# Layer 0's softmax made for two batches at once, and the table stage's statistics two pairs ahead

## The chip, the cores and the metric

The kernel runs on one core of one Trainium2 chip. The metric is the device time of one execution in microseconds (us). Of three executions of the kernel before the median is 2493.14 us, from 2478.44 to 2508.17. A core has five engines with queues of their own: TensorE (PE, with its weight loads as PEld), VectorE (DVE), ScalarE (ACT), GpSimd (POOL) and SyncE (SP). They meet only in semaphores.

## What is computed

Two layers of a graph network over 50000 nodes and 50000 edges, 128 features, all float32. The edges are sorted by target node. Layer 0 is an attention with four heads, layer 1 a linear message pass:

```python
h = jnp.maximum(_layernorm(x, axis=-1), 0.0)
# layer 0, with h as x; H = 4 heads of C = 32
q, k, v = (x @ Wq + bq), (x @ Wk + bk), (x @ Wv + bv)      # each reshaped to (n, H, C)
alpha = jnp.einsum('ehc,ehc->eh', q[dst], k[src]) / math.sqrt(C)
amax = jax.ops.segment_max(alpha, dst, num_segments=n)
ea = jnp.exp(alpha - amax[dst])
denom = jax.ops.segment_sum(ea, dst, num_segments=n)
alpha = ea / (denom[dst] + 1e-16)
out = jax.ops.segment_sum(v[src] * alpha[:, :, None], dst, num_segments=n)
x = x + out + (h @ Wskip + bskip)
# layer 1, again after layernorm and relu
send = h1[senders] + (edge_features @ We + We_bias)        # times the in-degree of the receiver
x = x + h_self + jax.ops.segment_sum(send, receivers, num_nodes)
```

## The kernel before

It has three stages. The **table stage** (0 to 360 us on the profile's clock) makes a table `kv_rows` in HBM: for each node its key and value, 256 numbers. 40 blocks of 1250 nodes (PB) are handled in 20 pairs. SyncE loads x; VectorE makes the layernorm statistics (`table_stats`, L763) and 14 small steps on them (`table_stat_step`, L734 to L756, the last is L747); ScalarE applies them with a relu (L1362); TensorE turns the result (L1530), ScalarE copies it (L1370), TensorE projects it to key and value (L1541); VectorE adds the offset (`table_rows`, L782) into one of two slots, and SyncE stores it. On VectorE the statistics of a pair stand among the rows of the pair before. Small side jobs (a search for each tile's first edge, the splitting of biases) stand between pairs.

**Layer 0** (360 to 1421 us) handles 50 batches (BATCHES) of 10 tiles (B) of 100 nodes (NODES); each tile sees a window of 128 edges (WIN). For a batch k:

- GpSimd issues ten indirect DMAs, `gathers(k)` (L680), which fetch the keys and values of the tile's edges into one of four slots of `kvs`. Batch k waits until batch k-4's values have been weighed (semaphore A.vw).
- TensorE: `turn_h` (L1601), `project_q` with one bias matmul a group (L1613) and one matmul a tile (L1617), `turn_member` (L1626), `gather_q` (L1638: each edge gets its node's q), `turn_alpha` (L1645), `turn_weights` (L1649), `skip` (L1658, L1663) and `aggregate` (L1671). Groups g = 0, 1, 2 are four, four and two tiles (FOURS).
- ScalarE: relus (L1394), copies out of TensorE's banks (`copy_h` L1401, `copy_q` L1408, `copy_member` L1416), the exponential (L1422).
- VectorE: `members` (L998: which edge belongs to which node), `scores` (L1010: q times k), `head_sums` (L1018), eight `soft_step`s on 40 rows (10 tiles x 4 heads, L1033 to L1052), `weigh` (L1058: values times weights into `vw`), `finish` (L1070: adds the node's x), and the statistics for layer 1 (`x1_stats` L1084 and `x1_stat_step`).
- SyncE loads x (`nodes`), the rows that mark segments (`segments`) and stores two batches at a time (`store`).

The softmax runs along the edges of the window, so its rows are (tile, head). Each engine's program has a `step0(k)`, which mixes batches k+1, k and k-1; its order is written by hand, and an engine's queue goes strictly in this order. Buffers: hnT three slots, q and memberT two, member three, kvs four; banks 0 to 2 for the front, 3 and 4 for gather_q, 5 for alpha and weights, 6 and 7 for skip and aggregate. The evac semaphore counts ScalarE's eight copies of a batch, the item semaphore TensorE's eight groups.

**Layer 1** (1431 to 2489 us) gathers again and aggregates; its code stays.

## Time and profile before

| | |
|---|---|
| median of three executions | 2493.14 us |
| the profiled execution | 2491.43 us |
| its span | 2489.7 us |
| TensorE busy | 1745.0 us (70%) |
| VectorE busy | 1352.4 us (54%) |
| ScalarE busy | 1015.7 us (41%) |
| GpSimd busy | 984.6 us (40%) |
| DMA | 303.47 MB, 122 GB/s on average |

The span is the time from the first to the last instruction in the trace, so 1.7 us of the execution lie around it. No engine is busy all the time, so shares alone do not say what bounds a stage. In a row of a timeline the first number is the start in us from the span's start, the second the time from the start of the first to the end of the last instruction of the row, and the brackets hold the idle time of the engine before it with what ended it; "remote" is a release whose sender the profile does not resolve.

### The profile page before, as it was taken

The numbers are of one execution on the slowest core, as the hardware profiler recorded it, in microseconds if no ns is written. First come the engines' busy times: TensorE is split into PE (matmuls) and PEld (weight loads), VectorE is DVE, ScalarE is ACT, GpSimd is POOL, SyncE is SP. The second block draws the span as 40 slices with busy tenths as digits, with TensorE's granted clock in tenths as the row PEclk, the third lists the DMA queues.
The fourth block names the chain that finished last, engine by engine and source line by source line (L and its number), as shares of the span: only waits on it lengthen the run. The fifth ranks groups of instructions, "written<-read, shape, count | busy, mean of one in ns | idle before, by whom it ended". The sixth has DMA issues, their size and how long they took to land.

```text
span 2489.7 us, 36544 instructions
## 1 busy us (share of the span) xinstructions
PE 1745.0 (70%) x12117; PEld 1602.2 (64%) x12118; DVE 1352.4 (54%) x3855; ACT 1015.7 (41%) x2472; POOL 984.6 (40%) x1021
## 2 busy tenths in 40 slices
...
GB/s 177 243 199 260 247 190 110 103 113 124 108 125 113 125 111 124 119 119 118 127 121 102 53 100 76 98 100 101 99 98 101 99 110 109 101 98 99 100 99 56
DMA packets 162175, 303.47 MB, mean 122 GB/s; under 512 B 104024, under 2 KB 107514, under 8 KB 156985
## 3 DMA queue, kind: packets, MB, share of 16 engines
...
q8 instruction: 100, 1.64, 0.3%
...
## 4 chain that ended last, share of the span: by engine, by line
PE 46%; issue 19%; DVE 14%; another core or an unknown queue 12%; ACT 5%; DMA 2%; SPq 1%; DVEq 0%; ACTq 0%
PE ps_b L1617 6%; PE ps_b L1738 5%; PE ps_b L1740 5%; PE ps_b L1739 5%; PE ps_b L1724 5%; PE ps_b L1638 4%; PE ps_b L1713 3%; DVE sb_kv L782 3%; PE ps_b L1613 2%; PE ps_b L1626 2%; DVE sb_st L763 2%; PE ps_b L1541 2%; PE ps_b L1723 2%; ACT sb_q L1362 2%
## 5 line engine op out<-in xcount | busy, mean ns | idle before, releaser
L680 POOL DMA_INDIRECT sb_kv<-kv_rows,sb_src_all x500 | 499.8, 1000 | 756.8 <-DVE sb_vw L1058 357.6
L707 POOL DMA_INDIRECT sb_kv<-x_rows,sb_src_all x500 | 472.0, 944 | 580.5 <-ACT sb_vw L1469 370.7
L1466 ACT ACTIVATE sb_hn<-sb_xn 100x128 f32<-100x128 f32 x500 | 241.8, 484 | 649.1 <-remote 314.2
L1738 PE MATMUL ps_b<-sb_w,sb_hT 128*100 128x128 f32 x1000 | 240.1, 327 | 166.5 <-issue 94.2
L1738 PEld LDWEIGHTS ps_b<-sb_w,sb_hT 128*100 128x100 f32 x1000 | 171.3, 207 | 180.3 <-issue 99.6
L1179 DVE COPY sb_hT<-ps_b 128x400 f32<-128x400 f32 x250 | 142.6, 571 | 244.8 <-remote 119.5
L1740 PE MATMUL ps_b<-sb_weaug,sb_memberT 66*100 66x128 f32 x1000 | 230.0, 316 | 19.5 <-issue 19.3
L1724 PE MATMUL ps_b<-sb_member,sb_vw 128*128 128x100 f32 x1000 | 201.2, 301 | 55.4 <-issue 55.4
L1469 ACT ACTIVATE sb_vw<-sb_kv 128x128 f32<-128x128 f32 x500 | 239.3, 479 | 0.0
L1613 PE MATMUL ps_b<-sb_bsplit,sb_ones_b 128*100 128x512 bf16 x150 | 74.5, 496 | 234.3 <-issue 163.9
L1394 ACT ACTIVATE sb_hn<-sb_xn,sb_nstat 100x128 f32<-100x128 f32 x500 | 231.2, 495 | 15.9 <-DMA sb_xn<-in_x 15.9
L1739 PE MATMUL ps_b<-sb_w,sb_hT 128*100 128x128 f32 x1000 | 230.0, 317 | 7.1 <-issue 7.1
L1541 PE MATMUL ps_b<-sb_w,sb_memberT 128*125 128x256 f32 x800 | 212.3, 408 | 13.0 <-DVE sb_kv L782 13.0
L1724 PEld LDWEIGHTS ps_b<-sb_member,sb_vw 128*128 128x128 f32 x1000 | 176.6, 218 | 56.6 <-issue 56.6
L1197 DVE TENSOR_TENSOR sb_xo<-ps_b,sb_xn 100x512 f32<-100x512 f32 x150 | 89.8, 599 | 202.8 <-PE ps_b L1740 97.8
L1617 PE MATMUL ps_b<-sb_w,sb_hT 128*100 128x128 f32 x1000 | 196.2, 357 | 0.0
L1617 PEld LDWEIGHTS ps_b<-sb_w,sb_hT 128*100 128x100 f32 x1000 | 187.6, 239 | 12.0
L1010 DVE TENSOR_TENSOR sb_prod<-ps_b,sb_kv 128x512 f32<-128x512 f32 x150 | 89.6, 597 | 184.1 <-remote 107.5
L1740 PEld LDWEIGHTS ps_b<-sb_weaug,sb_memberT 66*100 66x100 f32 x1000 | 172.3, 203 | 20.7 <-issue 20.7
L1613 PEld LDWEIGHTS ps_b<-sb_bsplit,sb_ones_b 128*100 128x100 bf16 x150 | 23.7, 158 | 247.9 <-issue 172.6
L1401 ACT COPY sb_hT<-ps_b 128x500 f32<-128x500 f32 x100 | 56.7, 576 | 309.1 <-remote 279.2
L1739 PEld LDWEIGHTS ps_b<-sb_w,sb_hT 128*100 128x100 f32 x1000 | 173.6, 205 | 6.6 <-issue 6.6
...
## 6 DMA issues: line engine op xcount, KB each, us to landing
...
sb_kv<-in_edge_attr SPq DMA_DIRECT2D x500, 32.0 KB
...
sb_kv<-kv_rows,sb_src_all POOLq DMA_INDIRECT x500
```

The costliest lines, as they stand in the source:

```text
L680: pool.indirect_dma_start(out=kvs[:, k % 4, t, :], out_offset=None, in_=kv_rows, in_offset=bass.IndirectOffsetOnAxis(ap=src_all[:, n:n + 1 ...
L707: pool.indirect_dma_start(out=xs1[:, k % 4, t, :], out_offset=None, in_=x1, in_offset=bass.IndirectOffsetOnAxis(ap=src_all[:, n:n + 1], ax ...
L1394: nc.scalar.activation(hn[:, t, :], xn[:, k % 5, t, :], ACT.Relu, scale=nstat[:, n, 0:1], bias=nstat[:, n, 1:2]).then_inc(A.relu, 1)
L1466: nc.scalar.activation(hn1[:, t, :], xn1[:, k % 4, t, 0:D], ACT.Relu, scale=xn1[:, k % 4, t, D:D + 1], bias=xn1[:, k % 4, t, D + 1:XW]).th ...
L1469: nc.scalar.activation(hs1[:, t, :], xs1[:, k % 4, t, 0:D], ACT.Relu, scale=xs1[:, k % 4, t, D:D + 1], bias=xs1[:, k % 4, t, D + 1:XW]).th ...
L1541: ins = nc.tensor.matmul(banks[2 + n % 4][0:ROWS, (t % 2) * 2 * D:(t % 2 + 1) * 2 * D], hpT[:, (3 * b + g) % 4, (t - first) * ROWS:(t - fi ...
L1613: nc.tensor.matmul(ps[0:NODES, 0:(last - first) * D].rearrange("n (t c) -> n t c", c=D), ones_b[:, 0:NODES], bsplit[:, 0:D].unsqueeze(1).t ...
L1617: ins = nc.tensor.matmul(ps[0:NODES, (t - first) * D:(t - first + 1) * D], hnT[:, k % 3, t, :], w0[:, 0, :], start=False, stop=t == last - 1)
L1724: ins = nc.tensor.matmul(banks[n % 2][:, at + NODES:at + 2 * NODES], hs1[:, t, :], member[:, (k + 2) % 3, t, :], start=True, stop=True)
L1738: nc.tensor.matmul(to, haT[:, s, t % 2, 0, :], w1[:, 0:D], start=True, stop=False)
L1739: nc.tensor.matmul(to, haT[:, s, t % 2, 1, :], w1[:, D:2 * D], start=False, stop=False)
L1740: ins = nc.tensor.matmul(to, aeT[:, (2 * k + t // 5) % 4, t % 5, :], weaug[0:EW + 1, 0:D], start=False, stop=True)
```

## The change

In the table stage VectorE makes the statistics of two pairs before the first rows, and from then on those of pair m+2 among the rows of pair m. The rows of keys and values have three slots in place of two. TensorE waits only for the four weights, and VectorE's first rows only for the two offsets; the splitting of biases moves from after pair 0 to after pair 3, and other small jobs by two to three blocks.

Layer 0 goes by pairs of batches (DUOS = 25). The softmax of batches 2p and 2p+1 is made at once on 80 rows (TWO): one turn of alpha, one set of eight steps, one exponential, one turn of the weights. The weighed values are written over the keys in `kvs`; the freed buffer is the fourth slot of member. Therefore the gathers of batch k wait for the aggregates of batch k-4 (A.agg), and members of batch k for those of batch k-4. The offset of q is the 101st row of q, and memberT has ones there, put there by two DMAs; the bias matmuls of project_q are gone, and gather_q contracts over 101 rows.

```diff
+        def kvp(b):
+            n = b % KV_SLOTS
+            return kvp_low[:, n, :, :] if n < 2 else kvp_high
...
             for j, w in enumerate((Wq, Wk, Wv, Ws)):
-                sp.dma_start(w0[:, j, :], w).then_inc(const_load, 16)
+                sp.dma_start(w0[:, j, :], w).then_inc(w0_load, 16)
             for j, b in enumerate((bk, bv)):
-                sp.dma_start(kvb[:, j * D:(j + 1) * D], b.partition_broadcast(128)).then_inc(const_load, 16)
+                sp.dma_start(kvb[:, j * D:(j + 1) * D], b.partition_broadcast(128)).then_inc(kvb_load, 16)
...
+                if k == 3:
+                    sp.wait_ge(P.stored[2], 32 * 13)
...
-            def segments(k):
-                wait(sp, A.soft, N_SOFT * (k - 1))
-                if k == 0:
+            def segments(p):
+                wait(sp, A.soft, N_SOFT * (p - 1))
+                if p == 0:
                     sp.wait_ge(seg_out, 16)
-                rows = seg_rows[B * k:B * (k + 1), :].unsqueeze(1).to_broadcast([B, HEADS, SEG])
-                sp.dma_start(segk[:, k % 2, :], rows).then_inc(A.seg[k % 2], 16)
+                rows = seg_rows[2 * B * p:2 * B * (p + 1), :].unsqueeze(1).to_broadcast([2 * B, HEADS, SEG])
+                sp.dma_start(segk[:, p % 2, :], rows).then_inc(A.seg[p % 2], 16)
...
+            sp.wait_ge(P.hT, 3 * PB)
+            sp.dma_start(q_raw[NODES:NODES + 1, :].rearrange("o (n c) -> o n c", c=D),
+                         bqb[:].unsqueeze(1).to_broadcast([1, 2 * B, D])).then_inc(rows_set, 16)
+            sp.wait_ge(P.kv, 5 * PB)
+            sp.dma_start(mT_raw[NODES:NODES + 1, :].rearrange("o (n c) -> o n c", c=D),
+                         ones[0:1, :].unsqueeze(1).to_broadcast([1, 2 * B, D])).then_inc(rows_set, 16)
...
             def gathers(k):
-                wait(pool, A.vw, k - 3)
+                wait(pool, A.agg, 3 * (k - 3))
...
-            for p in range(2):
-                pool.wait_ge(P.stored[p], 32 * (PB // 2))
+            for p in range(KV_SLOTS):
+                pool.wait_ge(P.stored[p], 32 * (14 if p == 0 else 13))
...
-                    dve.wait_ge(const_load, 16 * 15)
+                    dve.wait_ge(kvb_load, 16 * 2)
...
+                ahead = m + 2 < PAIRS
+                for b in range(2):
+                    for j in range(5):
                         table_rows(2 * m + b, j)
+                        if ahead and b == 0:
+                            table_stats(2 * m + 4 + j // 3, (0, 4, 8, 2, 6)[j], (4, 8, B, 6, B)[j])
+                            if j == 2:
+                                table_stats(2 * m + 5, 0, 2)
+                        if ahead and b == 1:
+                            for n in range(STAT_STEPS * j // 5, STAT_STEPS * (j + 1) // 5):
+                                table_stat_step(m + 2, n)
+
+            for m in range(2):
+                table_stats(2 * m, 0, B)
+                table_stats(2 * m + 1, 0, B)
+                for n in range(STAT_STEPS):
+                    table_stat_step(m, n)
+            for m in range(PAIRS):
+                table_pair(m)
...
-                wait(dve, A.agg, 3 * (k - 2))
-                dve.tensor_tensor(member[:, k % 3, first:last, :],
+                wait(dve, A.agg, 3 * (k - 3))
+                dve.tensor_tensor(member0(k)[:, first:last, :],
...
-                wait(dve, A.aT, k)
-                dve.tensor_reduce(alpha[:], prod.rearrange("e t (h c) -> e (t h) c", h=HEADS), AX_X, ALU.add
+                wait(dve, A.aT, k // 2)
...
             def weigh(k):
-                dve.wait_ge(A.wT, k + 1)
-                wait(dve, A.agg, 3 * k)
-                dve.tensor_tensor(vw.rearrange("e t (h c) -> e (t h) c", h=HEADS),
+                dve.wait_ge(A.wT, k // 2 + 1)
+                dve.wait_ge(A.prod, 3 * (k + 1))
+                weights = banks[5][:, BH * (k % 2):BH * (k % 2 + 1)]
+                dve.tensor_tensor(kvs[:, k % 4, :, 0:D].rearrange("e t (h c) -> e t h c", h=HEADS),
                                   kvs[:, k % 4, :, D:2 * D].rearrange("e t (h c) -> e t h c", h=HEADS),
-                                  banks[5][:, 0:BH].rearrange("e (t h) -> e t h", h=HEADS).unsqueeze(3)
+                                  weights.rearrange("e (t h) -> e t h", h=HEADS).unsqueeze(3)
                                   .to_broadcast([128, B, HEADS, CH]), ALU.mult).then_inc(A.vw, 1)
 
             def finish(k, g):
...
+            def second_scores(p):
+                k = 2 * p + 1
...
+            def weighed_sums(p):
+                k = 2 * p
+                nxt = real(k + 2)
+                weigh(k)
+                weigh(k + 1)
...
-                if real(k - 1):
-                    exps(k - 1)
...
+                if real(k) and k % 2 == 1:
+                    exps(k // 2)
...
             pe.wait_ge(const_made, 8)
-            pe.wait_ge(const_load, 16 * 15)
+            pe.wait_ge(w0_load, 16 * 4)
...
-                nc.tensor.matmul(ps[0:NODES, 0:(last - first) * D].rearrange("n (t c) -> n t c", c=D),
-                                 ones_b[:, 0:NODES], bsplit[:, 0:D].unsqueeze(1).to_broadcast([128, last - first, D]),
-                                 start=True, stop=False)
                 for t in range(first, last):
                     ins = nc.tensor.matmul(ps[0:NODES, (t - first) * D:(t - first + 1) * D], hnT[:, k % 3, t, :],
-                                           w0[:, 0, :], start=False, stop=t == last - 1)
+                                           w0[:, 0, :], start=True, stop=True)
                 ins.then_inc(A.item, 1)
...
+            def turn_alpha(p):
+                pe.wait_ge(A.alpha, 2 * (p + 1))
+                wait(pe, A.vw, 2 * p)
+                nc.tensor.transpose(banks[5][0:TWO, 0:WIN], alpha[:], ident[:]).then_inc(A.aT, 1)
+
+            def turn_weights(p):
+                pe.wait_ge(A.soft, N_SOFT * (p + 1))
...
-                    ins = nc.tensor.matmul(ps[0:NODES, (t - first) * D:(t - first + 1) * D], member[:, k % 3, t, :],
-                                           vw[:, t, :], start=False, stop=t == last - 1)
+                    ins = nc.tensor.matmul(ps[0:NODES, (t - first) * D:(t - first + 1) * D], member0(k)[:, t, :],
+                                           kvs[:, k % 4, t, 0:D], start=False, stop=t == last - 1)
...
+            def second_scores(p):
+                k = 2 * p + 1
+                nxt = real(k + 1)
+                gather_q(k, 2)
...
+            def weighed_sums(p):
+                k = 2 * p
+                nxt = real(k + 2)
+                aggregate(k, 0)
+                aggregate(k, 1)
+                skip(k, 2)
+                aggregate(k, 2)
```

TensorE in the middle of layer 0, with `ps_b` its banks, `sb_member` the membership tiles and `sb_w`, `sb_hT` the weights and the turned h. Before, from a turn of the weights to the turn of the next batch's h:

```order
L1649 MATMUL ps_b<-sb_ident,sb_wr 128x40
L1658 MATMUL ps_b<-sb_bsplit,sb_ones_b 100x512
L1663 MATMUL ps_b<-sb_w,sb_hT 100x128 x4
L1658 MATMUL ps_b<-sb_bsplit,sb_ones_b 100x512
L1663 MATMUL ps_b<-sb_w,sb_hT 100x128 x4
L1671 MATMUL ps_b<-sb_vw,sb_member 100x128 x8
L1658 MATMUL ps_b<-sb_bsplit,sb_ones_b 100x256
L1663 MATMUL ps_b<-sb_w,sb_hT 100x128 x2
L1671 MATMUL ps_b<-sb_vw,sb_member 100x128 x2
L1645 MATMUL ps_b<-sb_ident,sb_alpha 40x128
L1626 MATMUL ps_b<-sb_ident,sb_member 100x128 x6
L1638 MATMUL ps_b<-sb_q,sb_memberT 128x128 x8
```

Here one batch's skips and aggregates stand whole between the two turns on bank 5. Of the change, from a turn of the weights on (L1703 is aggregate, L1634 turn_h, L1670 gather_q, L1690 and L1695 skip, L1647 project_q):

```order
L1681 MATMUL ps_b<-sb_ident,sb_wr 128x80
L1703 MATMUL ps_b<-sb_kv,sb_member 100x128 x8
L1690 MATMUL ps_b<-sb_bsplit,sb_ones_b 100x256
L1695 MATMUL ps_b<-sb_w,sb_hT 100x128 x2
L1703 MATMUL ps_b<-sb_kv,sb_member 100x128 x2
L1690 MATMUL ps_b<-sb_bsplit,sb_ones_b 100x512
L1695 MATMUL ps_b<-sb_w,sb_hT 100x128 x4
L1703 MATMUL ps_b<-sb_kv,sb_member 100x128 x4
L1634 MATMUL ps_b<-sb_ident,sb_hn 128x100 x10
L1670 MATMUL ps_b<-sb_q,sb_memberT 128x128 x2
L1690 MATMUL ps_b<-sb_bsplit,sb_ones_b 100x512
L1695 MATMUL ps_b<-sb_w,sb_hT 100x128 x4
```

The aggregates of one batch stood between the turn of its weights and the turn of the next alpha. Now the aggregates of two batches follow one turn of the weights, the second batch's mixed with the turn of h and the last gather_q of later batches, and the next turn of alpha (L1677) comes after another batch's projection.

VectorE in layer 0, from the softmax's fourth step on; `sb_prod` are q times k, `sb_wr` the weights, `sb_xo` the layer's output. Before:

```order
L1042 SCALAR_TENSOR_TENSOR sb_fsum<-sb_segk,sb_er 40x128
L1044 SCALAR_TENSOR_TENSOR sb_tot<-sb_segk,sb_fsum 40x128
L1047 TENSOR_SCALAR sb_tot_e<-sb_tot 40x128
L1049 RECIPROCAL sb_rtot<-sb_tot_e 40x128
L1052 TENSOR_TENSOR sb_wr<-sb_er,sb_rtot 40x128
L1010 TENSOR_TENSOR sb_prod<-ps_b,sb_kv 128x256
L1058 TENSOR_TENSOR sb_vw<-sb_kv,ps_b 128x1280
L1018 TENSOR_REDUCE sb_alpha<-sb_prod 128x40
L998 TENSOR_TENSOR sb_member<-sb_drel_all,sb_iota 128x600
L1070 TENSOR_TENSOR sb_xo<-ps_b,sb_xn 100x4x128 x2
L1084 BN_STATS sb_st<-sb_xo 100x6 x8
L1070 TENSOR_TENSOR sb_xo<-ps_b,sb_xn 100x2x128
```

Here one weighing follows the last softmax step, and the head sums of the next batch follow it. Of the change, from the last softmax step on (L1069 that step, L779 the last statistics step of layer 1, L1076 weigh, L1088 finish, L1102 statistics, L1027 scores, L1035 head sums):

```order
L1069 TENSOR_TENSOR sb_wr<-sb_er,sb_rtot 80x128
L779 SCALAR_TENSOR_TENSOR sb_xo<-sb_ssum,sb_xo 100x20
L1076 TENSOR_TENSOR sb_kv<-sb_kv,ps_b 128x10x128 x2
L1088 TENSOR_TENSOR sb_xo<-ps_b,sb_xn 100x4x128 x2
L1102 BN_STATS sb_st<-sb_xo 100x6 x8
L1088 TENSOR_TENSOR sb_xo<-ps_b,sb_xn 100x2x128
L1102 BN_STATS sb_st<-sb_xo 100x6 x2
L1027 TENSOR_TENSOR sb_prod<-ps_b,sb_kv 128x512 x2
L1088 TENSOR_TENSOR sb_xo<-ps_b,sb_xn 100x4x128
L1027 TENSOR_TENSOR sb_prod<-ps_b,sb_kv 128x256
L1035 TENSOR_REDUCE sb_alpha<-sb_prod 128x40
L1088 TENSOR_TENSOR sb_xo<-ps_b,sb_xn 100x4x128
```

One weighing stood behind each softmax; now two stand behind one, and they write `sb_kv`. The finishes of the first batch follow, and those of the second are mixed with the scores of the batch after.

VectorE at the start of a pair in the table stage, `sb_kvb` the offsets, `sb_st` the statistics. Before:

```order
L782 TENSOR_TENSOR sb_kv<-ps_b,sb_kvb 125x512 x3
L818 CAST sb_st_i<-ps_b 8x125
L763 BN_STATS sb_st<-sb_kv 125x6 x10
L782 TENSOR_TENSOR sb_kv<-ps_b,sb_kvb 125x512
L763 BN_STATS sb_st<-sb_kv 125x6 x5
L782 TENSOR_TENSOR sb_kv<-ps_b,sb_kvb 125x512
L763 BN_STATS sb_st<-sb_kv 125x6 x5
L782 TENSOR_TENSOR sb_kv<-ps_b,sb_kvb 125x512
L734 TENSOR_TENSOR sb_ssum<-sb_st 125x20
L735 TENSOR_TENSOR sb_sdif<-sb_st 125x20
```

Here all ten statistics of a block stand ahead of the pair's first rows. Of the change (L795 statistics, L814 rows, L766 the first of the 14 steps):

```order
L795 BN_STATS sb_st<-sb_kv 125x6 x4
L814 TENSOR_TENSOR sb_xn<-ps_b,sb_kvb 125x512
L795 BN_STATS sb_st<-sb_kv 125x6 x4
L814 TENSOR_TENSOR sb_xn<-ps_b,sb_kvb 125x512
L795 BN_STATS sb_st<-sb_kv 125x6 x4
L814 TENSOR_TENSOR sb_xn<-ps_b,sb_kvb 125x512
L795 BN_STATS sb_st<-sb_kv 125x6 x4
L814 TENSOR_TENSOR sb_xn<-ps_b,sb_kvb 125x512
L795 BN_STATS sb_st<-sb_kv 125x6 x4
L814 TENSOR_TENSOR sb_kv<-ps_b,sb_kvb 125x512
L766 TENSOR_TENSOR sb_ssum<-sb_st 125x20
```

The statistics of the next pair stood ahead of the first rows and between them, now those of the pair after next stand in groups of four behind each row.

## Rows read from the trace of the kernel before

**Rows 1.** Stretches: us, busy PE PEld DVE ACT POOL (x instructions), PEclk, DMA share, GB/s.
```profile
0.00:360.00 360.00, 258.25 (x1217) 204.35 (x1218) 280.08 (x1030) 215.21 (x522) 12.68 (x21) 0.92 0.73 220
...
187.00:249.00 62.00, 48.71 (x240) 38.80 (x240) 49.87 (x190) 42.58 (x105) 0.00 (x0) 0.94 0.84 260
...
368.00:420.00 52.00, 11.06 (x51) 9.36 (x51) 0.00 (x0) 10.23 (x24) 37.85 (x40) 0.53 0.53 153
...
996.00:1058.00 62.00, 44.60 (x324) 41.19 (x324) 41.06 (x119) 23.89 (x57) 30.16 (x31) 0.86 0.41 119
```

**Rows 2.** Waits of the table stage, 0 to 360 us: total, times, longest.
```profile
ACT sb_q L1362 <- DVE sb_pstat L747: 72.5, 19, 5.9
...
PE ps_b L1530 <- DMA sb_berow<-in_L_gnn_We_bias: 22.7, 1, 22.7
...
DVE sb_st L763 <- DMA sb_kv<-in_x: 5.4, 2, 3.2
```

**Rows 3.** Timeline of VectorE, last rows of the table.
```profile
358.86 0.69 DVE L782 TENSOR_TENSOR sb_kv<-ps_b,sb_kvb 125x512 f32<-125x512 f32 x1 [0.17 <-PE ps_b L1541]
```

**Rows 4.** Timeline of GpSimd: last of forty gathers, first after it, one burst.
```profile
417.38 0.95 POOL L680 DMA_INDIRECT sb_kv<-kv_rows,sb_src_all  x1 [0.30 <-issue]
...
443.53 0.94 POOL L680 DMA_INDIRECT sb_kv<-kv_rows,sb_src_all  x1 [25.20 <-DVE sb_vw L1058]
...
946.76 0.95 POOL L680 DMA_INDIRECT sb_kv<-kv_rows,sb_src_all  x1 [4.93 <-DVE sb_vw L1058]
...
958.45 0.95 POOL L680 DMA_INDIRECT sb_kv<-kv_rows,sb_src_all  x1 [0.30 <-issue]
```

**Rows 5.** Timeline of TensorE around the burst of 946.8 us.
```profile
952.80 1.02 PE L1601 MATMUL ps_b<-sb_ident,sb_hn 100*128 100x100 f32 x10
...
961.71 0.67 PE L1613 MATMUL ps_b<-sb_bsplit,sb_ones_b 128*100 128x512 bf16 x1 [7.88 <-ACT sb_hT L1401]
...
965.16 1.24 PE L1617 MATMUL ps_b<-sb_w,sb_hT 128*100 128x128 f32 x8
...
969.71 1.91 PE L1671 MATMUL ps_b<-sb_vw,sb_member 128*100 128x128 f32 x16
```

**Rows 6.** Timeline of ScalarE, the copy of h behind that burst.
```profile
961.08 1.05 ACT L1401 COPY sb_hT<-ps_b 128x500 f32<-128x500 f32 x2 [8.40 <-remote]
```

**Rows 7.** Timeline of VectorE, scores inside that burst.
```profile
956.83 0.69 DVE L1010 TENSOR_TENSOR sb_prod<-ps_b,sb_kv 128x512 f32<-128x512 f32 x1 [1.70 <-remote]
```

**Rows 8.** Waits of layer 0, 440 to 1360 us: total, times, longest.
```profile
POOL sb_kv L680 <- DVE sb_vw L1058: 357.6, 46, 25.2
...
ACT sb_hT L1401 <- remote: 270.8, 74, 8.4
```

**Rows 9.** Timeline of TensorE in layer 0's first burst.
```profile
381.73 0.68 PE L1626 MATMUL ps_b<-sb_ident,sb_member 128*100 128x128 f32 x4
```

**Rows 10.** Timeline of ScalarE: copies of membership tiles in and after it.
```profile
403.54 0.59 ACT L1416 COPY sb_memberT<-ps_b 100x512 f32<-100x512 f32 x1 [8.82 <-remote]
...
424.72 0.36 ACT L1416 COPY sb_memberT<-ps_b 100x256 f32<-100x256 f32 x1
```

**Rows 11.** Timeline of ScalarE after the last gathers: copies of h.
```profile
1365.75 1.05 ACT L1401 COPY sb_hT<-ps_b 128x500 f32<-128x500 f32 x2 [8.44 <-remote]
...
1381.64 1.05 ACT L1401 COPY sb_hT<-ps_b 128x500 f32<-128x500 f32 x2 [0.80 <-PE ps_b L1601]
```

**Rows 12.** Groups of instructions, 560 to 1060 us: busy, mean ns, idle before.
```profile
L1613 PE MATMUL ps_b<-sb_bsplit,sb_ones_b 128*100 128x512 bf16 (+1 forms) x74 | 36.8, 498 | 122.2 <-issue 83.6 <-ACT sb_hT L1401 35.1 <-ACT sb_q L1408 3.0
...
L1049 DVE RECIPROCAL sb_rtot<-sb_tot_e 40x128 f32<-40x128 f32 x25 | 23.6, 944 | 0.4
...
L1036 DVE TENSOR_TENSOR_SCAN sb_smax<-sb_segk,sb_fmax 40x128 f32<-40x128 f32 x25 | 10.4, 416 | 0.4
```

**Rows 13.** Timeline of VectorE: first weighing and last finish of layer 0.
```profile
441.77 1.49 DVE L1058 TENSOR_TENSOR sb_vw<-sb_kv,ps_b 128x1280 f32<-128x1280 f32 x1 [0.16 <-PE ps_b L1649]
...
1420.50 0.41 DVE L1070 TENSOR_TENSOR sb_xo<-ps_b,sb_xn 100x256 f32<-100x256 f32 x1
```

More of the change, by code:

```diff
@@ L22 @@
 BH = B * HEADS
+TWO = 2 * BH
+DUOS = BATCHES // 2
 GROUP = B * NODES
@@ L35 @@
 X_SLOTS = 6
+KV_SLOTS = 3
 PAIRS = PB // 2
```

360 lines of the change are left out of this document (185 added, 175 removed).

## The prediction

> **What bounds the kernel now.** I read the table of stretches first, then the waits of each stage, then the order of time around one wait. The span is 2489.7 us and the profiled execution took 2491.4, 1.7 below the median of 2493.1; the sum is made against 2491.4. The change touches two of three stages: the key and value table (0 to 360 us) and layer 0 (360 to 1421). Layer 1 (1431 to 2489) keeps its code.
>
> In the table stage four resources stand side by side. The 62 us from 187 hold four pairs of blocks, so one pair takes 15.5 us; in it VectorE is busy 49.9/4 = 12.5 us, TensorE 12.2, ScalarE 10.6, and the DMA engines 0.84 of 15.5, or 13.0 [rows 1]. Nothing fills 15.5. The waits name what stretches it: ScalarE's relus wait 72.5 us in 19 waits, one a pair, for L747, the last step of the statistics that VectorE makes one pair ahead [rows 2]. At the start TensorE waits 22.7 us for the last constant [rows 2]. VectorE's last rows of the table (L782) end at 359.6 [rows 3].
>
> In layer 0 the order of time says more than busy shares. A batch issues 10 gathers, 1.25 us apart (0.95 each and 0.30 between), so a burst of 12.7 us; the reader is to see that TensorE's results are reported late while GpSimd issues them. At 952.8 TensorE turns ten tiles of h in 1.02 us; ScalarE, idle 8.4 us, copies them at 961.1, and TensorE stands idle 7.9 us for that copy [rows 5, 6]. The burst ran from 946.8 to 959.4: the release is 14.3 us after its start and 1.7 after its end [rows 4, 6]. In between only single reports pass, as the one that VectorE takes at 956.8 [rows 7]. The profile calls the releaser "remote", so no busy engine explains it. It repeats: 74 such waits make 270.8 us, and the gathers themselves wait 357.6 us in 46 waits for the weighed values (L1058) [rows 8]. At layer 0's start 40 gathers run in one piece for 50 us, to 418.3 [rows 1, 4]: TensorE has turned a group of membership tiles by 382.4 [rows 9], and ScalarE copies it at 403.5 only; after the last gather the copies come at once (424.7) [rows 10]. Without gathers the copy of h recurs after 15.9 us (1365.75 to 1381.64) [rows 11]; with them 25 batches take 946.76 - 443.53 = 503.2 us, 20.1 each [rows 4]. So layer 0's beat is burst, late release, rest of the batch, and not an engine's work: TensorE is busy 44.6 of 62 us [rows 1].
>
> **The change, part by part.** *Table stage, a gain.* Statistics two pairs ahead take L747 off the path of the relus; a third output slot takes off the small waits for stores; TensorE starts with the four weights. The bound is then VectorE. Its busy time in 0 to 360 is 280.1 us, none of it removed [rows 1]; with 5.4 us of waits for the first loads [rows 2] it can end no earlier than 286. DMA (13.0 a pair) and TensorE (12.2) lie within half a microsecond of VectorE's 12.5, so they will take turns in being late. I add 1 us a pair, 20 in all, chosen between 0 and the 3.0 lost today: 286 + 20 = 306, and 2 more for the two pairs of statistics that now stand before the first rows: 308. Gain 360 - 308 = 52 us, with bounds of 40 (2 us a pair lost) and 70 (nearly none). Moving the bias splitting and the head search costs nothing: they only change places on VectorE and are in the 280.1.
>
> *Layer 0, what is removed.* Three bias matmuls (L1613) of the q projection per batch; 74 of them take 36.8 us in 25 batches [rows 12]: at most 1.5 us a batch, and 0 where TensorE waits anyway. One softmax set in each pair: four scans of 0.42, the reciprocal of 0.94, and three short steps that I estimate at half a scan to two thirds of one, 0.8 together, make 3.4 us of VectorE a pair, if 80 rows cost what 40 do (the elements per row stay 128) [rows 12]. If 80 rows cost double, nothing is gained. One exponential, one turn of alpha and one of the weights go too, each shorter than a scan, beside the chain. The two DMAs for the constant rows lie before the first gather_q, which waits at the start of the burst in any case.
>
> *Layer 0, what is added.* Gathers of batch k now wait for the aggregates of batch k-4, not for its weighing. And with the softmax made once for both batches of a pair, both weighings and all six aggregates follow each other. So the releases of two bursts come close together, once a pair. Behind them, in GpSimd's queue, stand only gathers; but the whole of TensorE's chain waits on the reports that come late in a burst.
>
> Walk of a pair from T, the third aggregate of batch 2p. Burst A runs from T to T + 12.7. TensorE has the aggregates of 2p+1 mixed with turns and projections, about 7 us of work. Today reports are usual in the first microseconds of a burst and scarce until its release at 14.3 [rows 4, 6, 7]. If the last aggregate of 2p+1 is reported only with that release, burst B runs from T + 14.6 to 27.3 and its release is at 28.9. The turn of alpha for the next pair falls in B and is reported at its end. Then follow, by the four tiles in 1.08 us (965.16 to 966.24) and eight in 1.9 [rows 5]: one projection and a half (1.6), the turns (1.2, half a projection's passes), two skips (2.2) and two gather_q groups (1.9), 7 us in all; the turn of the weights 0.3; two weighings of 1.49 [rows 13], of which one precedes the aggregates; and three aggregates with a skip, 2.7. Sum 28.9 + 7 + 0.3 + 1.5 + 2.7 = 40.4, and 41 with a few semaphore steps. Today's pair is 40.3. So the late windows are as many as before and the saved work lies beside them.
>
> Layer 0's sum: from the release, which I put at 424.5, to the last finish at 1420.9 it is 996.4 now [rows 10, 13]. After: the first weighing came 17.3 after the release [rows 10, 13]; with 1.5 for weighing, 2.7 for aggregates and 4.0 for a second batch's scores and head sums, 25.5 to the first pair's third aggregate; then 23 pairs with bursts, P each; the last pair without gathers, 2 x 15.9 less 3 of bias matmuls, 29; and 11 for the other batch's aggregates, finishes and their statistics. 65.5 + 23 P; with P = 41 it is 1008.5, a loss of 12. Total: 2491.4 - 52 + 12 = **2451 us**. P between 40 and 42 gives 2428 to 2474.
>
> A rule of the Trainium skill speaks against reading a stall into the gathers at all: "SBUF — State Buffer", section "Who interferes with whom", says that DMA never contends with a compute engine and that PE and ACT never wait on anyone. The row shows TensorE idle 7.9 us with its operand's input finished [rows 5, 6], so the measurement would decide, unless the cause is another one that only coincides with bursts; that case is among the rivals.
>
> **Rivals.** (1) *The bursts join*: slower. If the last aggregate of 2p+1 is reported before T + 12.7, GpSimd issues 20 gathers in one piece, 25.3 us, and reports are scarce from 5 us on, as in the startup burst with its long gaps [rows 9, 10]. Release is at 25.3 + 1.6 = 26.9, and nothing of the chain is done by then, so from there it is what the startup's release showed: 17.3 us to the weighing [rows 10, 13], and 1.9 for the aggregates [rows 5]. P = 46: layer 0 takes 65.5 + 1058 = 1123.5, 127 more; 2491.4 - 52 + 127 = 2566. The point that decides: whether the report of one semaphore comes just before or after the end of burst A. For it: TensorE has only 7 us of work before that aggregate. Against it: its last steps wait for VectorE's finishes and ScalarE's copies, each another report.
>
> (2) *The bias matmuls and the softmax do come off the path.* If some reports pass early enough that the chain under burst B is done at its end, P = 40.3 - 2.5 = 37.8 (half of the 3.0 of bias work, and 1.0 of the softmax's 3.4). Layer 0: 65.5 + 869.4 = 934.9, 61.5 less: 2378. For it: before, the chain stood behind one release per batch, and now only one of two carries it. Against: alpha's turn comes late in the order.
>
> (3) *The stall is no matter of gathers.* Then what recurs is the pair without them, 31.8 less 3: P = 28.8, layer 0 728, and 2491.4 - 52 - 268 = 2171. This is the case in which the State Buffer page's rule holds. Against it stand 46 bursts with the release at their end and none without.
>
> (4) *The table stage does not gain*: stores, not statistics, hold it, at 260 GB/s [rows 1]. With case 1's layer 0, 2491.4 + 12 = 2503. Against: the DMA engines are idle 16% there.
>
> **How the numbers follow.** Chances: forecast 0.38; bursts join 0.31; chain shortened 0.24; no table gain 0.04; no matter of gathers 0.03. Measurements of this kernel tell 1%, 25 us, from no change: faster is below 2468, slower above 2518. The forecast's own range is 2410 (gain of 70, P = 40) to 2486 (40, P = 42); about 0.27 of its 0.38 lies below 2468 and 0.11 within 1%. Faster 0.27 + 0.24 + 0.03 = 0.54; same 0.11 + 0.04 = 0.15; slower 0.31. The range for 8 in 10 runs from just below the shortened chain, 2370, to the joined bursts, 2565; the sides left out are case 3 and the worse half of case 1's rival.
>
> **What would show it.** Table stage: no wait of relus for the last statistics step, VectorE's share near 0.9, last rows near 308 on the profile's clock. Layer 0: gathers come in bursts of 20 with a gap of about 2 us (forecast) or none (rival 1); distance between pairs 41, 46 or 38; copies of h wait on "remote" about twice 8 us a pair (forecast), once over 15 (rival 1), hardly (rival 3). Softmax steps on 80 rows at 0.42 us a scan and 0.94 the reciprocal. Wrong would be the forecast if layer 1 moved too, or if VectorE's steps on 80 rows took twice as long.

## The result, and the profile after

The changed kernel takes 2508.0 us (median of 21), the one before 2490.6 (median of 21): a ratio of 1.0061, 95% interval 1.0039 to 1.0083. The forecast was 2451, 1.6% faster; the change made it 0.6% slower. The profiled execution's span is 2508.4 us against 2489.7, so 18.7 us have to be found.

Stretches of the changed kernel (us from the span's start), with the columns of [rows 1]: the table stage, four and a half pairs in it, one pair of layer 0, and layer 1.

```profile
0.00:314.00 314.00, 247.10 (x1217) 196.50 (x1218) 278.49 (x1028) 215.57 (x522) 12.67 (x21) 0.96 0.82 253
187.00:249.00 62.00, 54.12 (x275) 42.76 (x274) 55.96 (x215) 48.48 (x119) 0.00 (x0) 0.97 0.92 292
799.00:843.00 44.00, 30.32 (x218) 27.50 (x217) 24.55 (x70) 15.33 (x37) 19.97 (x21) 0.84 0.38 110
1455.00:2508.00 1053.00, 739.43 (x5498) 706.64 (x5496) 403.17 (x990) 402.32 (x1000) 471.34 (x500) 0.81 0.41 97
```

VectorE's busy time in the table stage is 278.5 us as before (280.1), but the stage is over at 314 us instead of 360: VectorE is busy 56.0 of 62 us, where it was 49.9. Layer 1 takes what it took: from its first gather to the end 1053.9 us, and 1054.2 before. The ends of the stages, on VectorE (last rows of the table) and on GpSimd (first gather of layer 0, first of layer 1):

```profile
313.55 0.69 DVE L814 TENSOR_TENSOR sb_kv<-ps_b,sb_kvb 125x512 f32<-125x512 f32 x1 [0.17 <-PE ps_b L1574]
```

```profile
323.18 0.97 POOL L712 DMA_INDIRECT sb_kv<-kv_rows,sb_src_all  x1 [214.95 <-DMA kv_rows<-sb_kv]
```

```profile
1454.48 0.94 POOL L739 DMA_INDIRECT sb_kv<-x_rows,sb_src_all  x1 [58.39 <-SPq L658]
```

The kernel before had 358.86 [rows 3], 368.58 and 1435.47. So the table stage gives 45 us, and layer 0, from first gather to first gather, takes 1131.3 us where it took 1066.9: it costs 64. The sum is +19.

In the table stage the 19 waits of the relus for the last statistics step, 72.5 us [rows 2], are gone; only the very first, 14.0 us (15.1 before), is left. The largest sum of waits left is

```profile
ACT sb_memberT L1403 <- PE ps_b L1563: 81.6, 87, 6.3
```

Layer 0's waits, 405 to 1380 us (total, times, longest):

```profile
POOL sb_kv L712 <- PE ps_b L1703: 389.5, 23, 32.9
ACT sb_q L1441 <- remote: 238.4, 26, 10.5
...
ACT sb_hT L1434 <- remote: 119.4, 25, 6.9
...
DVE sb_kv L1076 <- PE ps_b L1681: 83.6, 22, 5.1
...
POOL sb_kv L712 <- remote: 55.1, 22, 2.7
```

The 270.8 us of copies of h waiting on "remote" [rows 8] have become 238.4 of copies of q and 119.4 of copies of h, in 26 and 25 waits: two late windows a pair, of 9.2 and 4.8 us on average where the forecast had twice 8. One pair in the timeline of GpSimd, from the first gather of burst A to the next pair's:

```profile
798.06 0.94 POOL L712 DMA_INDIRECT sb_kv<-kv_rows,sb_src_all  x1 [17.25 <-PE ps_b L1703]
...
809.30 0.95 POOL L712 DMA_INDIRECT sb_kv<-kv_rows,sb_src_all  x1 [0.30 <-issue]
812.75 0.94 POOL L712 DMA_INDIRECT sb_kv<-kv_rows,sb_src_all  x1 [2.50 <-remote]
...
824.55 0.95 POOL L712 DMA_INDIRECT sb_kv<-kv_rows,sb_src_all  x1 [0.30 <-issue]
841.24 0.94 POOL L712 DMA_INDIRECT sb_kv<-kv_rows,sb_src_all  x1 [15.75 <-PE ps_b L1703]
```

Burst A ends at 810.25, GpSimd waits 2.50 us for a late report, burst B runs to 825.5. ScalarE and TensorE in the same pair:

```profile
812.32 0.58 ACT L1441 COPY sb_q<-ps_b 100x512 f32<-100x512 f32 x1 [10.46 <-remote]
...
824.47 0.57 ACT L1434 COPY sb_hT<-ps_b 128x500 f32<-128x500 f32 x1 [6.13 <-remote]
827.29 0.57 ACT L1434 COPY sb_hT<-ps_b 128x500 f32<-128x500 f32 x1 [2.24 <-PE ps_b L1647]
```

```profile
825.10 2.03 PE L1647 MATMUL ps_b<-sb_w,sb_hT 128*100 128x128 f32 x8 [5.16 <-issue]
...
827.92 2.03 PE L1647 MATMUL ps_b<-sb_w,sb_hT 128*100 128x128 f32 x8 [0.58 <-ACT sb_hT L1434]
829.74 1.06 PE L1656 MATMUL ps_b<-sb_ident,sb_member 128*100 128x128 f32 x4
...
831.17 1.00 PE L1656 MATMUL ps_b<-sb_ident,sb_member 128*100 128x128 f32 x6
...
835.97 0.23 PE L1681 MATMUL ps_b<-sb_ident,sb_wr 80*128 80x80 f32 x1
837.78 0.46 PE L1703 MATMUL ps_b<-sb_kv,sb_member 128*100 128x128 f32 x2 [1.58 <-DVE sb_kv L1076]
```

The copy of q comes 2.1 us after the end of A, the first copy of h 1 us before the end of B, the second 1.8 us after it. Both halves of h had been turned by 819.94. TensorE starts again at 825.10 and turns the weights (L1681) 10.9 us later, at 835.97. Up to about 831 its granted clock is 0.50, the lower of its two levels, after 5.16 us without work:

```profile
825.00:830.00 5.00, 4.32 (x19) 3.88 (x20) 2.06 (x8) 2.27 (x7) 0.49 (x1) 0.50 0.18 49
832.00:834.00 2.00, 2.00 (x19) 1.90 (x18) 1.35 (x5) 2.00 (x7) 0.00 (x0) 1.00 0.04 8
```

Eight passes take 2.03 us there, and 1.04 at the full clock:

```profile
832.22 1.04 PE L1695 MATMUL ps_b<-sb_w,sb_hT 128*100 128x128 f32 x8
```

The kernel before shows the same behind its release: after 7.88 us without work [rows 5] the clock is 0.50, and eight passes take 1.92.

```profile
961.00:963.00 2.00, 1.29 (x5) 1.16 (x6) 0.25 (x1) 1.64 (x4) 0.00 (x0) 0.50 0.00 0
```

```profile
962.17 1.92 PE L1617 MATMUL ps_b<-sb_w,sb_hT 128*100 128x128 f32 x8
```

VectorE had the changed kernel's weights ready at 833.2:

```profile
827.42 0.42 DVE L1050 TENSOR_TENSOR_SCAN sb_fmax<-sb_segk,ps_b 80x128 f32<-80x128 f32 x1 [3.90 <-PE ps_b L1677]
...
831.97 0.95 DVE L1066 RECIPROCAL sb_rtot<-sb_tot_e 80x128 f32<-80x128 f32 x1
...
832.96 0.29 DVE L1069 TENSOR_TENSOR sb_wr<-sb_er,sb_rtot 80x128 f32<-80x128 f32 x1
...
836.24 2.88 DVE L1076 TENSOR_TENSOR sb_kv<-sb_kv,ps_b 128x1280 f32<-128x1280 f32 x2 [2.89 <-PE ps_b L1681]
```

### The profile page after: what moved, and what is told of

Read it like the earlier page. It is cut to its first block, busy times and chain, and to the rows that moved or that the text cites. A ratio compares the mean times of both kernels' runs of the same rounds, so it can differ in the third digit from the quotient of the medians.

```text
span 2508.4 us, 35796 instructions
## 1 busy us (share of the span) xinstructions
PE 1750.2 (70%) x11917; PEld 1591.1 (63%) x11918; DVE 1277.9 (51%) x3655; ACT 1002.9 (40%) x2447; POOL 972.3 (39%) x1021
## 3 DMA queue, kind: packets, MB, share of 16 engines
q1 hardware_dynamic: 120901, 201.21, 27.9%
## 4 chain that ended last, share of the span: by engine, by line
PE 46%; another core or an unknown queue 25%; issue 10%; DVE 9%; ACT 7%; DMA 2%; SPq 0%; ACTq 0%; DVEq 0%
PE ps_b L1806 5%; PE ps_b L1808 5%; PE ps_b L1807 4%; PE ps_b L1792 4%; PE ps_b L1670 4%; PE ps_b L1703 4%; PE ps_b L1647 3%; PE ps_b L1695 3%; PE ps_b L1574 3%; PE ps_b L1781 3%; PE ps_b L1656 3%; ACT sb_hn L1427 2%; PE ps_b L1634 2%; PE ps_b L1791 2%
## 5 line engine op out<-in xcount | busy, mean ns | idle before, releaser
L712 POOL DMA_INDIRECT sb_kv<-kv_rows,sb_src_all x500 | 487.8, 976 | 800.0 <-PE ps_b L1703 389.5
L1806 PE MATMUL ps_b<-sb_w,sb_hT 128*100 128x128 f32 x1000 | 240.1, 328 | 179.2 <-issue 105.3
L1647 PE MATMUL ps_b<-sb_w,sb_hT 128*100 128x128 f32 x1000 | 186.1, 345 | 207.6 <-ACT sb_q L1441 101.7
L1647 PEld LDWEIGHTS ps_b<-sb_w,sb_hT 128*100 128x100 f32 x1000 | 157.7, 219 | 229.6 <-ACT sb_q L1441 108.6
L1806 PEld LDWEIGHTS ps_b<-sb_w,sb_hT 128*100 128x100 f32 x1000 | 171.7, 207 | 193.1 <-issue 111.0
L1807 PE MATMUL ps_b<-sb_w,sb_hT 128*100 128x128 f32 x1000 | 231.4, 318 | 10.8 <-issue 10.8
L1441 ACT COPY sb_q<-ps_b 100x512 f32<-100x512 f32 x150 | 76.0, 506 | 284.3 <-remote 261.9
L1808 PEld LDWEIGHTS ps_b<-sb_weaug,sb_memberT 66*100 66x100 f32 x1000 | 172.5, 204 | 20.4 <-issue 20.2
L1027 DVE TENSOR_TENSOR sb_prod<-ps_b,sb_kv 128x512 f32<-128x512 f32 x150 | 87.5, 598 | 187.8 <-remote 83.9
L1574 PEld LDWEIGHTS ps_b<-sb_w,sb_memberT 128*125 128x125 f32 x800 | 147.0, 197 | 55.6 <-issue 29.0
L1670 PE MATMUL ps_b<-sb_q,sb_memberT 101*128 101x128 f32 x1000 | 157.3, 315 | 32.5 <-issue 17.9
```

The source lines that it names most:

```text
L712: pool.indirect_dma_start(out=kvs[:, k % 4, t, :], out_offset=None, in_=kv_rows, in_offset=bass.IndirectOffsetOnAxis(ap=src_all[:, n:n + 1 ...
L1574: ins = nc.tensor.matmul(banks[2 + n % 4][0:ROWS, (t % 2) * 2 * D:(t % 2 + 1) * 2 * D], hpT[:, (3 * b + g) % 4, (t - first) * ROWS:(t - fi ...
L1647: ins = nc.tensor.matmul(ps[0:NODES, (t - first) * D:(t - first + 1) * D], hnT[:, k % 3, t, :], w0[:, 0, :], start=True, stop=True)
L1670: ins = nc.tensor.matmul(banks[3 + a % 2][:, (t - first) * D:(t - first + 1) * D], memberT[:, k % 2, t, :], qsb[:, k % 2, t, :], start=Tru ...
L1806: nc.tensor.matmul(to, haT[:, s, t % 2, 0, :], w1[:, 0:D], start=True, stop=False)
L1807: nc.tensor.matmul(to, haT[:, s, t % 2, 1, :], w1[:, D:2 * D], start=False, stop=False)
```

## The experiments

The kernel before was timed beside them on the same chip: 2489 us for e1 to e4, 2496 for e5 to e8 and 2487 for e9 to e12 (both on a second chip), and 2584 for e13 to e15 on a third; a ratio below is to the kernel before on the same chip. e1, e7, e8, e9, e11, e12 and e15 are medians of four executions, the others have one each. The layer 0 period below is the mean distance of the softmax's reciprocals between 500 and 1150 us, for a pair of batches; it is 40.4 before and 43.9 after.

**e1, the table stage alone.** Layer 0 of the kernel before.

> The kernel before with the change's table stage alone (statistics two pairs ahead, third slot for rows, early start, moved side jobs); layer 0 as before. If the parts add up, the table ends at 314 us on the profile's clock as in the changed kernel, layer 0 keeps 20.2 us a batch, and the time is 2491 - 45 = 2446 us. If the earlier end of the table is paid back in layer 0 (the stores of the last rows collide with the first gathers), layer 0 is longer than its 1066.9 us from first gather to first gather of layer 1, and the time stays above 2470 us.

2441.6 us, ratio 0.9812 (0.9795 to 0.9829), period 40.6. The parts add up: the table stage is worth 48 us (2489.2 - 2441.6), and layer 0's new order costs 66 (2508.0 - 2441.6).

**e2, e3, e5: what makes the reports late.** Each starts from the changed kernel; these are the lines that matter.

```diff
 # e2
-                for t in range(B):
+                for t in range(B if k < 4 else 1):
 # e3, on SyncE
+            def plain_loads(k):
+                wait(sp, A.agg, 3 * (k - 3))
+                for t in range(B):
+                    n = (B * k + t) % 390
+                    sp.dma_start(kvs[:, k % 4, t, :], kv_rows[WIN * n:WIN * (n + 1), :]).then_inc(A.kvp[k % 4], 16)
...
-            for k in range(BATCHES):
+            for k in range(4):
                 gathers(k)
 # e5: e3, and on GpSimd
+            for k in range(4, BATCHES):
+                wait(pool, A.agg, 3 * (k - 3))
+                for t in range(3 * B):
+                    pool.iota(kvb[:], pattern=[[1, 2 * D]], base=0, channel_multiplier=0,
+                              allow_small_or_imprecise_dtypes=True).then_inc(A.idle, 1)
+                    pool.wait_ge(A.idle, 3 * B * (k - 4) + t + 1)
```

> The changed kernel, but from batch 4 on only the first tile of a batch is gathered; nine tiles keep stale keys and values, so the output is not the reference's. Theory of late reports (TensorE's reports come late while GpSimd issues gathers): both late windows go, the pair falls from 43.8 us to some 30, and the time to 2508 - 22 x 14 = 2200 us. Theory of the order (what stands between the turns of alpha and of the weights on TensorE sets the pair): the pair stays near 40 us and the time above 2400.

> The changed kernel, but from batch 4 on SyncE loads the same number of bytes (ten times 128 rows of 1 KB) from consecutive rows of the table by plain DMAs into the same slots, behind the same aggregates; GpSimd issues nothing, and the output is not the reference's. If late reports come from GpSimd's issuing, the pair is as short as with few gathers, some 30 us, 2200 us in all. If they come from the traffic into the slots of kvs, the pair stays at 40 us or more and the time near 2500.

> The kernel with plain loads by SyncE, and GpSimd now makes 30 iotas of 128x256 in place of each batch's ten gathers, behind the same aggregates, into a buffer that nobody reads; the output is not the reference's for the reason of the plain loads. If any work on GpSimd delays TensorE's reports, the pair is 40 us or more again and the time near 2500 us. If only the issuing of indirect DMAs does, the pair stays at 27.6 us and the time within 1% of 2138.

2139.6, 2138.1 and 2146.2 us, each with a period of 27.9. Stretches of e3 and of e5, columns as above:

```profile
500.00:1050.00 550.00, 483.40 (x4084) 451.48 (x4082) 455.59 (x1278) 302.97 (x731) 0.00 (x0) 0.99 0.56 173
```

```profile
500.00:1050.00 550.00, 483.46 (x4082) 451.32 (x4081) 457.58 (x1275) 304.34 (x734) 408.16 (x1182) 0.99 0.56 173
```

The same bytes (at 173 GB/s, where the pair above moved 110) without GpSimd's indirect DMAs leave TensorE busy 88% at a granted clock of 0.99; 408 us of iotas on GpSimd change nothing. So neither that many bytes nor work on GpSimd delays TensorE's reports, but the indirect DMAs that GpSimd issues do. What in them does it is open: the plain loads differ in the engine that issues, in the kind of DMA and in reading consecutive rows, and plain DMAs issued by GpSimd were not tried. Nor do the traces tell whether TensorE sends late or the others see it late.

Rival 3 falls with it. The Trainium skill's page "SBUF — State Buffer", section "Who interferes with whom", says that TensorE and ScalarE never wait on anyone. It speaks of ports, and no run here shows a wait for a port; but taken as the prediction's third rival took it, as a rule against any stall by gathers, it does not hold here: the waits are for semaphores, 270.8 us of ScalarE's alone [rows 8].

**e4, bursts joined.**

```diff
-                wait(pool, A.agg, 3 * (k - 3))
+                wait(pool, A.agg, 3 * (k - k % 2 - 2))
```

> The changed kernel, but the gathers of both batches of a pair wait for the aggregates of the second one, so that 20 gathers run in one piece, 25 us. By the prediction's rival the release comes 1.6 us after the end, and the rest of the chain behind it: the pair is 46 us or longer (it also starts some 9 us later after the first batch's aggregates), 2508 + 23 x 2.3 = 2560 us at least. If it does not matter whether the bursts touch, the pair stays at 43.8 us and the time within 1% of 2508.

2637.0 us, period 49.6, and the softmax's first step waits up to 18.5 us (two of its waits):

```profile
740.01 0.42 DVE L1050 TENSOR_TENSOR_SCAN sb_fmax<-sb_segk,ps_b 80x128 f32<-80x128 f32 x1 [18.45 <-remote]
...
786.05 0.42 DVE L1050 TENSOR_TENSOR_SCAN sb_fmax<-sb_segk,ps_b 80x128 f32<-80x128 f32 x1 [13.62 <-issue]
```

So 20 gathers in one piece are dearer, 129 us against the change's own order. Part of it can be the later start: here burst A, too, waits for the second batch's aggregates, which the rival did not have, and no run separates the two.

**e6, single batches with plain loads.**

> The table stage of the change with layer 0 as before (one batch at a time), and plain loads by SyncE in place of the gathers from batch 4 on, behind the same weighings; the output is not the reference's. It tells what the order by pairs is worth where no reports come late. If the pair order is the better one by itself, as meant, this takes longer than the 2138 us of the changed kernel with plain loads: 15.9 us a batch, 31.8 a pair, so 2138 + 23 x 4.2 = 2235 us. If the pair order is the worse one in any case, it takes less than 2138.

2119.7 us, 13.4 a batch (26.8 a pair, 27.9 by pairs). With prompt reports the order by pairs is the slower one, by 18 us between these single executions and by 1.1 us a pair in the traces, though it has dropped the bias matmuls and half of the softmax's steps. The stretch of e6, and two waits of e3:

```profile
500.00:1050.00 550.00, 511.86 (x4331) 477.70 (x4332) 533.93 (x1489) 311.50 (x744) 0.00 (x0) 0.99 0.54 169
```

```profile
DVE sb_kv L1090 <- PE ps_b L1695: 49.7, 20, 2.5
...
PE ps_b L1717 <- DVE sb_kv L1090: 31.6, 20, 1.6
```

VectorE is busy 97% of the stretch in e6 and 83% in e3. The order by pairs does save its work, 23.1 us a pair against 26.0, but leaves it idle 4.8 us a pair, and 2.5 of them are the wait for the turned weights, once a pair; in e6 the same wait is 0.2 us a batch. That this open chain is all of the difference was not tested.

**e7, e8: gathers in pieces.** e7 changes the changed kernel, e8 the one of e1:

```diff
 # e8
-                wait(pool, A.vw, k - 3)
                 for t in range(B):
+                    if t == 0:
+                        wait(pool, A.vw, k - 3)
+                    if t == 3 and k >= 4:
+                        wait(pool, A.agg, 3 * (k - 3))
+                    if t == 6 and k >= 4:
+                        wait(pool, A.qe, 3 * (k - 2) + 2)
+                    if t == 8 and k >= 4:
+                        wait(pool, A.qe, 3 * (k - 2) + 3)
```

> The changed kernel, but the 20 gathers of a pair go in pieces of three or four, and each piece waits for one more report of TensorE (the aggregates 1 and 2 of the second batch, the gather_q groups 1 and 2 of batch 2p+3, the turn of alpha). If reports are late only after some 5 us of unbroken gathers, GpSimd pauses before that and the pair falls to between 32 and 38 us: 2508 - 22 x 8 = 2330 us, with bounds of 2250 and 2390. If each gather delays the reports whatever stands around it, the pauses only add to the pair, and the time is 2508 us or more.

> The table stage of the change with layer 0 as before, but the ten gathers of a batch go in pieces of three, three, two and two, each behind one more report of TensorE (the batch's aggregates, then gather_q groups 1 and 2 of the batch two ahead). If pieces let the reports through, the batch falls from 20.2 us to between 16.5 and 18.5: 2442 - 46 x 2.5 = 2327 us. If not, 2442 or more.

2443.5 us (ratio 0.9797, 0.9779 to 0.9815; period 40.2) and 2301.6 (0.9238, 0.9213 to 0.9264; 34.3). Copies of h in e1 and in e8, 500 to 1150 us:

```profile
L1400 ACT COPY sb_hT<-ps_b 128x500 f32<-128x500 f32 x64 | 36.2, 577 | 208.6 <-remote 193.5 <-PE ps_b L1616 9.1 <-issue 3.4
```

```profile
L1407 ACT COPY sb_hT<-ps_b 128x500 f32<-128x500 f32 x76 | 42.3, 577 | 133.9 <-remote 94.5 <-PE ps_b L1607 21.1 <-PE ps_b L1623 14.5
```

193.5 us of late reports in 64 copies became 94.5 in 76. e7 missed its forecast of 2330. In its trace the waits are often over when GpSimd reaches them: it issued 17 gathers from 816.35 us on with one break over 0.3 us, of 0.64. That fits the miss, but was not tested by itself.

**e9, weights turned early**, on the changed kernel's TensorE:

```diff
                 skip(k - 1, 0)
-                skip(k - 1, 1)
-                if nxt:
-                    gather_q(k + 1, 0)
-                    gather_q(k + 1, 1)
                 turn_weights(p)
+                skip(k - 1, 1)
...
                 aggregate(k, 2)
+                if nxt:
+                    gather_q(k + 2, 0)
+                    gather_q(k + 2, 1)
```

> The changed kernel, but on TensorE the turn of the weights stands before the second skip, and the two gather_q groups of the next batch behind the first batch's aggregates. In the trace of the changed kernel TensorE needs 11 us from the release to the turn of the weights, where the prediction had 7, and the weights are ready 2.8 us before they are turned. If this chain sets the pair, the pair falls from 43.8 by 1.5 to 3 us and the time from 2508 to between 2440 and 2475 us. If the late windows alone set it, whatever stands in TensorE's queue, the time stays within 0.5% of 2508.

2435.8 us, ratio 0.9787 (0.9712 to 0.9862), period 40.4: 72 us less than the changed kernel, for the turn of the weights moved ahead of one skip and two gather_q groups in TensorE's queue, 3.5 us a pair where 1.5 to 3 were expected. It lands near the 2451 that the prediction gave to the changed kernel.

**e10 and e13, pauses without waits for TensorE**, on e1's kernel: iotas after the third, sixth and eighth gather, eight in e10 (3.3 us) and three in e13 (1.2 us).

> The table stage of the change with layer 0 as before, and in each batch's burst GpSimd makes eight iotas of 128x256, some 3 us, after the third, sixth and eighth gather; no waits for TensorE are added. If a pause alone lets TensorE's reports through, the waits for the copies of h shorten as with the pieces and the batch takes 17 to 19 us: 2330 to 2400 us in all. If the pieces helped only because GpSimd followed TensorE's reports, the time is near the 2442 us of the same kernel without pauses, or above.

> As the kernel with pauses in layer 0, but three iotas instead of eight in each, some 1.2 us. With long pauses the copies of h waited 1.1 us only, but GpSimd needed 12.5 + 9.8 = 22 us a batch and VectorE waited for the gathered rows. With short ones GpSimd needs 12.5 + 3.7 = 16.2 us. If a pause by itself lets the reports through, the batch falls to 17 to 18.5 us and the time to 2442 - 46 x 2.5 = 2327 us (2290 to 2370). If 1.2 us is too short or GpSimd must wait for TensorE, 2442 or more.

e10 took 2522.8 us, and from 500 to 1150 us copies of h waited 28.8 us in all, nearly all of it for the turns themselves (L1607):

```profile
L1407 ACT COPY sb_hT<-ps_b 128x500 f32<-128x500 f32 x58 | 31.0, 578 | 28.8 <-PE ps_b L1607 28.5
```

```profile
DVE sb_prod L1016 <- DMA sb_kv<-kv_rows,sb_src_all: 214.5, 24, 10.7
```

The reports are prompt, but GpSimd needs 22.4 us a batch, and that is the bound: VectorE waits 214.5 us for rows between 450 and 1000 us. With short pauses: 2326.2 us, 0.900 of the kernel before, 16.5 a batch, where e1's unbroken bursts have 20.3. So a pause is enough, and GpSimd need not wait for TensorE.

**e11, e12, e14, e15: how far it goes.** e11 puts layer 1's gathers in the same pieces (behind R.ha, groups 0, 2 and 3); e12 adds the change's 101st row; e14 has one break in each ten; e15 is e9 with pieces in both layers.

> The kernel with pieces in layer 0 (2302 us), and layer 1's ten gathers of a batch in the same pieces, behind groups 0, 2 and 3 of the next batch's sums. Layer 1 shows the same late reports (ScalarE waits 6.9 us inside a burst) at 19.3 us a batch. If the cause is the same there, it falls to 16.5 to 18.5 us: 2302 - 46 x 1.8 = 2219 us. If layer 1 is bound by something else, it stays within 1% of 2302.

> The kernel with pieces in both layers and the change's offset of q as the 101st row of q, without the bias matmuls of project_q. They stand on TensorE between the copy of h and the copy of q, some 0.5 us in each batch at full clock and as much again behind them: if that is on layer 0's path, 23 to 50 us less than the kernel with pieces in both layers. If the batch waits for reports and not for TensorE's work, the two are within 0.5% of each other.

> The table stage of the change, single batches in layer 0, and in both layers one break in the middle of a batch's ten gathers, behind one report of TensorE (gather_q group 1 of the batch two ahead; group 2 of the next batch's sums). Pieces of three and two gave 2096 us, no breaks 2442. If reports turn late after four gathers, pieces of five get most of it but not all: 2150 to 2250 us. If the number of gathers in a piece does not matter, 2096; if five are as bad as ten, above 2400.

> The changed kernel with the weights turned early (2436 us) and the gathers of both layers in pieces. Layer 1 in pieces gives 206 us less, as between the two kernels with single batches (2302 and 2096). Layer 0 in pieces gave 65 us with the old place of the weights. Together 2436 - 206 - 50 = 2180 us. If pairs are worth anything once reports are prompt, it comes below the 2096 us of single batches; with plain loads they were 18 us behind.

e11: 2096.0 us, ratio 0.8417 (0.8381 to 0.8453). e12: 2091.5, 0.8394 (0.8355 to 0.8433); the two intervals overlap, so the bias matmuls are worth nothing that can be told. e14: 2300.5, 0.890 of its kernel before. e15: 2225.1, 0.861 (0.8559 to 0.8660), 45 us above its forecast. Its period is 40.0 a pair, against 34.9 by single batches in e11, so in this layer pairs stay well behind; and it is no shorter than with the early weights (40.4) or the pieces (40.2) alone. By the ratios e15 is only 2% behind e11, but they are to kernels before on two chips, 2487 and 2584. Layer 1 in e11 and in e14:

```profile
1500.00:2000.00 500.00, 419.18 (x3484) 398.15 (x3483) 253.60 (x640) 257.70 (x639) 301.77 (x317) 0.94 0.55 130
```

```profile
1500.00:2000.00 500.00, 356.60 (x2675) 335.21 (x2674) 198.17 (x484) 196.99 (x485) 231.03 (x245) 0.83 0.42 100
```

317 gathers against 245 in 500 us. On e14's chip unbroken bursts issue 230 (e13) and the smaller pieces 311 (e15), so pieces of five bring little in layer 1, while layer 0 of e14 goes at 16.9 us a batch.

## Why the prediction missed

**Table stage.** Forecast 52 us, measured 45 in the trace and 48 in e1. The floor was VectorE's busy time, and it is now busy 90% of the four and a half pairs. What the forecast added to the floor of 286 was 22 us; it is 28. The rival that stores hold the stage fell: the DMA engines moved 292 GB/s, where it had taken 260 for the limit.

**Bursts.** Forecast: two bursts a pair, separated, the last aggregate of the second batch reported only with the first burst's release at T + 14.6. Measured: T + 14.7 (812.75 - 798.06), and two separate bursts. The second release was forecast at T + 28.9; the second copy of h starts at T + 29.2, but the first one already at T + 26.4 (in 21 pairs from 448.9 us on between 21.6 and 27.1). The rival of joined bursts did not occur; e4, which joins them, is slower, 49.6 us a pair where the rival said 46.

**The step that failed** is the term "7 us in all" in the walk of a pair, for TensorE's queue from the second release to the turn of the weights. It is 11.5 us, from the first copy of h (824.47) to 835.97. Three parts were missing. The sum has one projection and a half, but a batch has two and a half: the first stands ahead of alpha's turn, and with that turn and the wait for the second copy of h it takes the 2.8 us from 825.10 to 827.92. From the first copy's start to TensorE's first pass are 0.6. And the rest takes 8.0 in place of 7, because its first passes run at a granted clock of 0.50, 0.8 more for the projection and 0.4 for the turns; the forecast took its price from 965.16 [rows 5], when the clock had risen, while the row of 962.17 had 1.92 for the same eight passes.

Against that, the first copy of h was released 2.5 us earlier than forecast, which the sum had no reason for, so the weights are turned at T + 37.9 in place of 35.9. Turn and weighing took the 1.8 forecast, the aggregates with a skip 3.5 in place of 2.7. The walk is 26.4 + 11.5 + 1.8 + 3.5 = 43.2 against 40.4 in the forecast, which was then rounded up to 41; the mean pair is 43.8. The first and the last burst A, and the last finish:

```profile
405.77 0.95 POOL L712 DMA_INDIRECT sb_kv<-kv_rows,sb_src_all  x1 [32.88 <-PE ps_b L1703]
...
1368.74 0.94 POOL L712 DMA_INDIRECT sb_kv<-kv_rows,sb_src_all  x1 [16.97 <-PE ps_b L1703]
```

```profile
1439.41 0.41 DVE L1088 TENSOR_TENSOR sb_xo<-ps_b,sb_xn 100x256 f32<-100x256 f32 x1
```

The 22 pairs between the two take 963.0 us where the forecast's 41 gives 902: 61 more. The table stage gave 7 less, and from the last burst A to the last finish are 71 us where the forecast has 81. Together that is 58 us, and result and forecast are 57 apart. e9 takes a skip and two gather_q groups out of this queue and lands at 2436, inside the 2428 to 2474 given for P = 40 to 42. So the mechanism was right, and the queue behind the release was mis-sized; the sign of the whole hung on it.

**Softmax on 80 rows.** 0.42 us a scan and 0.95 the reciprocal, as forecast: 80 rows cost what 40 do. **Rival 2** (the saved work comes off the path, P = 37.8) did not occur, and e9 with 40.4 did not reach it either.

**Chances.** "Slower by over 1%" had 0.31, "within 1%" 0.15, and the second came true, by a way that no case held: the forecast's own case with a longer queue. "Faster", with 0.54, was wrong.

## What to carry to other kernels

If waits end on "remote" and only while GpSimd issues indirect DMAs, break the issue into pieces of two or three with a gap, by a wait on a later step of the work or by a short instruction; here, from e1 to e11, it took 14% off, without a change of any computation. When waits sit on one release, count every instruction in the queue between it and the next release, those ahead of the step you follow too, and at the speed that the engine has after its stall. An operation that opens the next chain (the turn of the weights) goes before work that nobody waits for.

## What the runs showed that had not been expected

- Of what was tried, only the indirect DMAs issued by GpSimd delay TensorE's reports; 30 iotas a batch (408 us busy of 550) and plain DMAs of the same bytes, issued by SyncE, do not.
- Three gaps of 1.2 us in ten gathers are enough in layer 0 (16.5 us a batch); in layer 1 one gap in ten is not (20.4, against 21.7 unbroken and 16.1 in smaller pieces on that chip).
- How much it costs seems to differ by chip: the kernel before took 2487 to 2496 us on two chips and 2584 on a third. In 500 us of layer 1, unbroken bursts issued 230 gathers on the third (e13) and 240 to 251 on the others; with pieces it was 311 (e15) and 317 (e11). What in the chip makes the difference was not tried.
- TensorE's granted clock follows: 0.80 to 0.84 where its reports are late, 0.90 in e11, 0.99 in layer 0 of e3.
